# A gated cross-attention and FP4 feed-forward block: filled tiles on TensorE, values for four quads at once, and a new order of all parts

**Trace summary.** The page is one execution under the profiler, slowest core; times in us unless marked ns, Lnnn a source line. Parts: engine busy times, 40 slices in busy tenths (PEclk is TensorE's granted clock), DMA queues, the critical chain, the costliest instruction groups (busy, mean ns, idle before and its releaser), DMA issues. The chain is left out here.

```text
span 2038.2 us, 50187 instructions
## 1 busy us (share of the span) xinstructions
PE 1930.9 (95%) x18360; PEld 1682.5 (83%) x18360; DVE 1817.0 (89%) x3118; ACT 1240.5 (61%) x2772; POOL 1273.5 (62%) x1740
## 2 busy tenths in 40 slices
PE   1579999999999999999999999999999999999996
PEld 1457888888888888888888888888888888888875
DVE  6248999999999999999999999999999999999986
ACT  1356666666666666666666666666666666666541
POOL 2236766766676667667666766676676667666541
PEclk9689999999999999999999999999999999999997
DMA  2566556655655565566556545655564565456300
GB/s 86 111 132 124 112 111 121 123 115 111 127 119 111 118 126 118 111 121 123 113 113 123 123 110 117 127 115 113 121 123 115 112 126 121 108 118 117 64 22 21
DMA packets 206468, 226.31 MB, mean 111 GB/s; under 512 B 27280, under 2 KB 193680, under 8 KB 193936
## 3 DMA queue, kind: packets, MB, share of 16 engines
q1 hardware_dynamic: 199696, 221.53, 52.3%
q10 hardware_dynamic: 6528, 1.57, 0.4%
HBM read 154.34 MB, written 67.11 MB: 109 GB/s over the span
## 5 line engine op out<-in xcount | busy, mean ns | idle before, releaser
L874 PE MATMUL ring<-wguT,xqT 128*128 128x512 f32 (+1 forms) x2304 | 553.1, 384 | 2.3 <-DVE xqT L694 2.3
L874 PEld LDWEIGHTS ring<-wguT,xqT 128*128 128x128 f32 x2304 | 410.4, 189 | 65.5 <-DVE xqT L694 3.1
L874 PE MATMUL ring<-wdT,hqT 128*128 128x256 f32 (+1 forms) x2304 | 331.6, 293 | 6.8 <-DVE hqT L694 6.8
L584 ACT ACTIVATE pr<-st_bank 128x512 f32<-128x512 f32 x512 | 309.8, 605 | 36.2 <-PE st_bank L937 33.6
L750 DVE TENSOR_REDUCE mneg<-s_bank 128x8 f32<-128x1024 f32 x256 | 306.6, 1198 | 27.2 <-PE s_bank L967 27.0
L874 PEld LDWEIGHTS ring<-wdT,hqT 128*128 128x128 f32 (+1 forms) x2304 | 291.9, 190 | 25.4 <-DVE hqT L694 7.3
L462 POOL TENSOR_TENSOR h<-u,yh 128x192 f32<-128x192 f32 x128 | 85.7, 669 | 226.2 <-DVE u L734 226.0
L937 PE MATMUL st_bank<-qs,ks 99*128 99x128 bf16 x2048 | 202.3, 221 | 15.6 <-DMA qs<-mT 7.7
L458 POOL TENSOR_TENSOR h<-u,yh 128x512 f32<-128x512 f32 x128 | 193.4, 1511 | 27.2 <-DVE u L729 18.2
L937 PEld LDWEIGHTS st_bank<-qs,ks 99*128 99x128 bf16 x2048 | 142.3, 98 | 53.7 <-issue 23.4
L466 POOL TENSOR_SCALAR qx_s<-qx_amax 128x32 f32<-128x32 f32 x64 | 101.8, 1591 | 123.8 <-DVE qx_amax L671 123.8
(11 more groups left out here) (126 smaller groups left out, 4519.4 us busy)
## 6 DMA issues: line engine op xcount, KB each, us to landing
ks<-k_scr SPq DMA_DIRECT2D x384, 128.0 KB, 7.3
q_scr<-qparts SPq DMA_DIRECT2D x384, 64.0 KB
k_scr<-kparts SPq DMA_DIRECT2D x384, 64.0 KB
qs<-q_scr SPq DMA_DIRECT2D x64, 384.0 KB, 4.8
x_in<-in_x_dram SPq DMA_DIRECT2D x64, 256.0 KB, 2.9
c_in<-in_ctx_dram SPq DMA_DIRECT2D x64, 256.0 KB, 8.6
qs<-q_scr SPq DMA_DIRECT2D x64, 256.0 KB, 5.5
x<-in_x_dram SPq DMA_DIRECT2D x64, 256.0 KB, 2.7
```

The source lines that it names most:

```text
L584: nc.scalar.activation(pr[:, n % PR_BUFS], st_bank[:].rearrange("p (h t) -> p h t", h=4), ACT.Exp).then_inc(p_ready, 1)
L874: ins = pe.matmul(dst, lhs[a][k], rhs[b][k], start=(k == 0 and i == 0), stop=(k == n - 1 and i == 2))
```

**Starting point.**

| what | value |
|---|---|
| median of three executions | 2037.91 us |
| the profiled execution, and its span | 2040.05 us, 2038.2 us |
| TensorE matmul busy (PE) | 1930.9 us, 95% |
| VectorE busy (DVE) | 1817.0 us, 89% |
| ScalarE busy (ACT) | 1240.5 us, 61% |
| GpSimd busy (POOL) | 1273.5 us, 62% |
| DMA queue of the transfers, share of 16 engines | 52.3%; in all 226.31 MB |
| PE from the down product of one group to that of the next (started 1020.00 and 1049.50 us) | 29.50 us |
| PE busy in the first 100 us, the next 100, and the last 138 | 35.84, 80.56, and 45.68 + 41.43 + 27.37 us |
| three products of 256 columns over 256 rows, twice (keys: 12 matmuls, started 1002.89, next part 1004.36) | 1.47 us |

**Reference program.**

```python
Q, K, V = layernorm(x) @ W_q.T + b_q, ctx @ W_k.T + b_k, ctx @ W_v.T + b_v      # 16 heads of 16
x = x + tanh(g_xattn) * (softmax(Q K^T / 4) V @ W_o.T + b_o)
# fp4(t): blocks of 16 along the last axis, scale = max|t| / 6, each value rounded to the nearest of
# 0, 0.5, 1, 1.5, 2, 3, 4, 6 times the scale, then scaled back; all in float32
a = fp4(layernorm(x))
hidden = silu(a @ fp4(w_gate).T) * (a @ fp4(w_up).T)
x = x + tanh(g_ffn) * (fp4(hidden) @ fp4(w_down).T)
```

**Change tried.** The last tile of the down product has 64 of 128 rows. It is now filled: the high part of the hidden values stands in rows 0 to 63 and once more in rows 64 to 127, the weights' high part in rows 0 to 63 and their low part in rows 64 to 127, so two matmuls of 128 rows do what three of 64 rows did. ScalarE writes the second copy. The row maxima's parts are padded with zeros from 48 to 128 columns for their transpose. The values product is issued once for the four quads of a sequence, in place of twice for two. The first norm is written over its input, the context has one buffer in place of two, the probabilities five in place of three. The order of the parts is new on all engines and on the DMA queue, and the last group's store moves from nine iterations behind to eight. The cut diff (the orders of ScalarE and GpSimd, all of VectorE's but a stretch, the bank order, the setup and renamed semaphores are left out):

```diff
-DEPTH = 9
+DEPTH = 8
...
-PR_BUFS = 3
+PR_BUFS = 5
...
-        c_in = sb("c_in", [P, 2, BATCHES, D])
+        c_in = sb("c_in", [P, BATCHES, D])
...
-        xn = sb("xn", [P, BATCHES, D])
...
-        mparts = sb("mparts", [P, BATCHES, MAX_ROWS, HEADS], BF16)
+        mparts = sb("mparts", [P, BATCHES, P // HEADS, HEADS], BF16)
...
+                    b = ring[:, len(tiles) % 4, :].rearrange("p (k t) -> p k t", k=2)[0:rows_, 0:n]
+                    hi = wdT[0][0:rows_, k:k + n, :]
+                    lo = wdT[1][:, k:k + n, :] if rows_ == P else wdT[0][LAST:P, k:k + n, :]
+                    tiles.append(([(hi, b)], [(lo, hi, b)],
...
             def load_x(g):
-                wait_from(sp, xn_ready, 2 * (g - 1))
+                wait_from(sp, xnT_ps, g - 1)
                 sp.dma_start(x_in[:, g % 2], x_g[g]).then_inc(x_loaded[g % 2], 16)
 
             def load_c(g):
-                wait_from(sp, cT_ps, g - 1)
-                sp.dma_start(c_in[:, g % 2], c_g[g]).then_inc(ctx_loaded[g % 2], 16)
+                wait_from(sp, cT_ps, g)
+                sp.dma_start(c_in[:], c_g[g]).then_inc(ctx_loaded, 16)
...
             for it in range(ITERS):
-                if (g := group(it, 9)) is not None:
-                    store(g)
-                if (g := group(it, 5)) is not None:
-                    load_residual(g)
                 if (g := group(it, 2)) is not None:
-                    send_q(g, 0)
-                if (g := group(it, 2)) is not None:
-                    send_k(g, 0)
-                if (g := group(it, 2)) is not None:
-                    send_q(g, 1)
+                    send_k(g, 1)
+                if (g := group(it, 0)) is not None:
+                    load_c(g)
                 if (g := group(it, 2)) is not None:
                     send_q(g, 2)
                 if (g := group(it, 2)) is not None:
-                    send_k(g, 1)
+                    send_k(g, 2)
                 if (g := group(it, 0)) is not None:
                     load_x(g)
-                if (g := group(it, 2)) is not None:
-                    send_k(g, 2)
+                if (g := group(it, 8)) is not None:
+                    store(g)
                 if (g := group(it, 2)) is not None:
                     load_ops(g)
-                if (g := group(it, 0)) is not None:
-                    load_c(g)
+                if (g := group(it, 4)) is not None:
+                    load_residual(g)
+                if (g := group(it, 1)) is not None:
+                    send_q(g, 0)
+                if (g := group(it, 1)) is not None:
+                    send_q(g, 1)
+                if (g := group(it, 1)) is not None:
+                    send_k(g, 0)
...
+                if c == 2:
+                    nc.scalar.activation(hqT[0][LAST:P, KF - 1, :], hidden_psum(c, KF - 1, 1)[0:LAST, 0], ACT.Identity).then_inc(hqT_hi, 1)
...
-                wait_from(act, pv_ps, (n - PR_BUFS) // 2 + 1)
+                wait_from(act, pv_ps, (n - PR_BUFS) // 4 + 1)
...
-                    low_part(xnT, XNT, xnT_hi, xnT_lo, g)
...
-                    aggregate(stats, mv, ln1, ln1_scale, g)
...
+                if (g := group(it, 6)) is not None:
+                    gate_A(g, 1)
+                if (g := group(it, 1)) is not None:
+                    low_part(xnT, XNT, xnT_hi, xnT_lo, g)
                 if (g := group(it, 7)) is not None:
                     quantise_h(g, 8)
                 if (g := group(it, 5)) is not None:
                     quantise_x(g, 0)
                 if (g := group(it, 7)) is not None:
                     quantise_h(g, 9)
+                if (g := group(it, 3)) is not None:
+                    row_max(g, 2)
                 if (g := group(it, 5)) is not None:
                     quantise_x(g, 2)
-                if (g := group(it, 6)) is not None:
-                    gate_A(g, 1)
                 if (g := group(it, 5)) is not None:
                     quantise_x(g, 3)
-                if (g := group(it, 1)) is not None:
-                    low_part(cT, CT, cT_hi, cT_lo, g)
+                if (g := group(it, 6)) is not None:
+                    gate_C(g, 1)
                 if (g := group(it, 5)) is not None:
                     quantise_x(g, 4)
...
+                dst = bank(DN)[:, b * D:(b + 1) * D]
+                for part in range(2):
+                    pe.matmul(dst, hqT[part][:, KF - 1, b * SEQ:(b + 1) * SEQ], wdT[0][:, KF - 1, :], start=(part == 0), stop=False)
+                lhs = [[t[:, k, b * SEQ:(b + 1) * SEQ] for k in range(KF - 1)] for t in hqT]
+                rhs = [[t[:, k, :] for k in range(KF - 1)] for t in wdT]
+                product(dst, lhs, rhs, False).then_inc(down_ps, 1)
...
-                pe.transpose(pv_bank[0:MAX_ROWS * HEADS, 0:SEQ // 2].bitcast(BF16), mparts[:, b].rearrange("p t h -> p (t h)"),
+                pe.transpose(pv_bank[:, 0:SEQ // 2].bitcast(BF16), mparts[:, b].rearrange("p t h -> p (t h)"),
                              identb[:]).then_inc(mT_ps, 1)
...
-            def values(g, pair):
-                b = pair // 2
-                pe.wait_ge(p_ready, 8 * g + 2 * pair + 2)
-                if pair == 0:
+            def values(g, b):
+                pe.wait_ge(p_ready, 8 * g + 4 * b + 4)
+                if b == 0:
                     wait_from(pe, oT_ready, 2 * g)
                     pe.wait_ge(mT_ready, 2 * g + 2)
-                if pair == 2:
+                else:
                     pe.wait_ge(oT_ready, 2 * g + 1)
                     if g + 1 < GROUPS:
                         pe.wait_ge(mT_ready, 2 * g + 3)
-                for q in (2 * pair, 2 * pair + 1):
-                    q4 = q % 4
+                for q4 in range(4):
                     for i in range(4):
                         ins = pe.matmul(pv_bank[32 * i:32 * i + 32, q4 * SEQ:(q4 + 1) * SEQ],
-                                        va[:, g % VA_BUFS, b, 4 * q4 + i, :], pr[:, (8 * g + q) % PR_BUFS, i, :], start=True, stop=True)
+                                        va[:, g % VA_BUFS, b, 4 * q4 + i, :], pr[:, (8 * g + 4 * b + q4) % PR_BUFS, i, :], start=True, stop=True)
                 ins.then_inc(pv_ps, 1)
```

More of the change, by code:

```diff
@@ L147, in flamingo_block @@
         x_loaded = [sem(f"x_loaded{i}") for i in range(2)]
-        ctx_loaded = [sem(f"ctx_loaded{i}") for i in range(2)]
+        ctx_loaded = sem("ctx_loaded")
         ln1 = sem("ln1")
@@ L271, in weight_tiles @@
             tiles = []
-            for i, (w, src) in enumerate(((wqT, x_in[:, 0]), (wkT, x_in[:, 1]), (wvT, c_in[:, 0]), (woT, c_in[:, 1]))):
+            for i, (w, src) in enumerate(((wqT, x_in[:, 0]), (wkT, x_in[:, 1]), (wvT, c_in[:]), (woT, wo_in))):
                 b = ring[:, i, :].rearrange("p (k t) -> p k t", k=KD)
-                tiles.append((lambda part, w=w: w[part][:], b, P,
+                tiles.append(([(w[0][:], b)], [(w[1][:], w[0][:], b)],
                               [(b[:, k, t * P:(t + 1) * P], src[:, t, k * P:(k + 1) * P]) for k in range(KD) for t in range(KD)],
@@ L280, in weight_tiles @@
                     b = ring[:, len(tiles) % 4, :]
-                    tiles.append((lambda part, k=k, col=col, w=w: wguT[part][:, k, col:col + w], b[:, 0:w], P,
+                    hi, lo = (wguT[part][:, k, col:col + w] for part in range(2))
+                    tiles.append(([(hi, b[:, 0:w])], [(lo, hi, b[:, 0:w])],
                                   [(b[:, t * P:(t + 1) * P], gu[:, col // P + t, k * P:(k + 1) * P]) for t in range(w // P)],
@@ L306, in _ @@
                 sp.dma_start(x_in[:, i], rows(w)).then_inc(w_loaded, 16)
-            for i, w in enumerate((w_v, w_o)):
-                sp.dma_start(c_in[:, i], rows(w)).then_inc(w_loaded, 16)
+            sp.dma_start(c_in[:], rows(w_v)).then_inc(w_loaded, 16)
+            sp.dma_start(wo_in, rows(w_o)).then_inc(w_loaded, 16)
             gu = gu_in.rearrange("p (t d) -> p t d", d=D)
@@ L503, in _ @@
                     product_C(g, 0)
+                if (g := group(it, 5)) is not None:
+                    block_scale(qx, xq_steps, g)
+                if (g := group(it, 6)) is not None:
+                    product_A(g, 1)
+                if (g := group(it, 6)) is not None:
+                    product_C(g, 1)
+                if (g := group(it, 1)) is not None:
+                    split_1(qf, qparts, q_split, g, qf_ready)
         @block.scalar
@@ L511, in _ @@
             nc.scalar.activation(xnT[0][:, :, 0:P], bv_t[:].unsqueeze(2).broadcast_to([P, KD, P]), ACT.Identity).then_inc(bias_v, 1)
-            for n, (dst, psum, rows_, _, _) in enumerate(weight_tiles()):
+            for n, (highs, _, _, _) in enumerate(weight_tiles()):
                 act.wait_ge(w_ps, n + 1)
-                nc.scalar.activation(dst(0)[0:rows_], psum[0:rows_], ACT.Identity).then_inc(w_hi, 1)
+                for hi, psum in highs:
+                    nc.scalar.activation(hi, psum, ACT.Identity).then_inc(w_hi, 1)
```

(120 more changed lines are left out.)

167 lines of the change are left out of this document (52 added, 115 removed).

**Predicted.** TensorE bounds the kernel before, VectorE the changed one at about 28.3 us a group; 64 groups times 1.2 us saves 77 us, the pipeline ends about 5, giving 1957 us from 2038, range 1928 to 1995 us.

**After the run.** Change in run time: +2.1%.

The changed kernel took 2083.41 us (median of four executions, 2076.63 to 2085.43), the kernel before beside it 2039.16 us: a ratio of 1.0209, 95% interval 1.0197 to 1.0221. It is slower by 2%.

The account below looks back on a forecast made before the run.

Parts of the forecast that it names:

- TensorE sets the pace before the change: Steady part of the kernel before: TensorE never idle, 29.50 us a group, 64 groups making 1888 of 2038 us.
- The sizes of TensorE's savings: Per group: down product 0.84 us less, fewer values visits 0.5, filled maxima transposes 0.3 to 0.4; TensorE needs about 27.8.
- VectorE becomes the limit at about 28.3 us: Steady part after the change: VectorE's 27.7 us of work a group plus remaining waits and small gaps set about 28.3 us.
- The change takes nothing off: VectorE's work, busy 375.73 of 400 us before, was taken to stay at 27.7 us a group.
- The single context buffer and the later transfer issues have most of a group's time to hide in, so I price them at nothing: One context buffer and later DMA issues were taken to cost nothing, with DMA 58% busy.
- The strongest way to the other side: Late context loads, scales or exponentials stall a closed loop 2 us a group: 30.3 us, about 2085 us; slower given 0.04.
- The shallower pipeline should give about 5 us at the ends: Filling and draining the pipeline were expected to take about 5 us less in all.

Follow-up runs that it names:

- the fills alone: The kernel before, order and buffers kept, with only the down tile filled and the maxima's transpose padded: 1971.29 us, ratio 0.9674.
- the split loads: The changed kernel with the three query loads issued ahead of the output store and the six key loads left behind it: 1990.80 us, ratio 0.9773.

**Why the prediction was wrong.**

**The main cause.** 1957 us were forecast and 2083.41 measured. The changed kernel is slower because its new DMA issue order puts the output store, which waits for the last result of an earlier group, in front of the nine loads of a group's queries and keys (the operand loads). In the kernel before, the queue waited as long at its store, 6.8 us a group, but the operand loads were already out: they left at 1014.88 us, directly behind the last key part, and the store at 1026.44. After the change the queue stood 6.7 us a group in front of the store with the loads behind it, the first scores came 14.3 us after the start of the result's instruction, and TensorE waited for the keys in every group, 2.03 us in one of them. The residual load stands behind the same store and held GpSimd 3.4 us a group. With three of the nine loads put back ahead of the store and nothing else touched, both waits were gone and the kernel took 1990.80 us in place of 2083.41, faster than before by 2.3%. The converse holds too: the kernel before with only its store moved ahead of its loads took 2402.12 us (one execution) in place of 2037.62. The Trainium skill, "DMA: Bandwidth & Descriptors", section "Anatomy of one DMA — SWDGE (gpsimd) path", states that DMA engines don't wait on semaphores, and that any such wait happens on the issuing sequencer before dispatch. The trace agrees: nothing was issued from 1017.9 to 1024.1 us, though the last key part had been sent by 1017.4.

**Point by point.**

- "TensorE sets the pace before the change": right. It was busy 400 of 400 us, and shortening two of its tiles in the unchanged order moved the period from 29.50 to 28.33 us.
- The sizes of TensorE's savings: right. A down product was forecast at 2.08 us and took 2.02; the fills were forecast at 1.1 to 1.2 us a group and brought 1.17 (1971.29 us with the fills alone). Merging the values products was forecast to save 0.5 us a group. A block of four quads takes 1.01 us in place of two of 0.58, so 16 matmuls are 0.43 us and each block adds 0.15; the entry costs 0.12 more (four transposed scores take 0.32 us ahead of a 32-column tile and 0.20 otherwise). That is 0.27 for each of two blocks saved, 0.54 a group. TensorE's work of about 27.8 us was forecast; with the split loads it is busy 389.89 of 400 us at a period of 28.58, that is 27.9. The Trainium skill, "TensorEngine Tiling (Array Packing)", section "Key Properties", says that a change of the tiling mode drains TensorE, and the 0.12 us ahead of a 32-column tile agrees.
- "VectorE becomes the limit at about 28.3 us": right in kind, once the transfers are out of the way (28.58 us, VectorE 97% busy). In the changed kernel as it is, it never came to that.
- "The change takes nothing off" VectorE, 27.7 us a group: it put something on. VectorE was busy 28.67 us a group in the changed kernel, with the same number of instructions, and 27.82 with the split loads.
- "The single context buffer and the later transfer issues have most of a group's time to hide in, so I price them at nothing": **this is the step that failed**, for the transfer issues. Most of a group was not free. The operand loads take 12 to 13 us from the first issue to the last landing, the queue executes its waits in order, and the result that the store waits for is the last thing that VectorE gives for a group. The read that was missing is a comparison of what each queue entry waits for with what stands behind it. The queue's own waits in the trace of the kernel before, between 400 and 1600 us, show how long it stands at the store:

```profile
SPq L342 <- DVE x L782: 279.6, 41, 6.9
```

  For the context buffer the price held: no context load ranks among the long waits of the changed kernel.
- The strongest way to the other side was a closed loop with 2 us of stalls a group, 28.3 + 2 = 30.3 us, at 2085 us. A closed loop it was, but it was named with late context loads, scales and exponentials, not with the store and the loads behind it, and given a chance of 4%. That its time nearly came out is in part luck: the 30.25 us measured are 28.67 of VectorE's work and 1.58 of its waiting.
- "The shallower pipeline should give about 5 us at the ends": it did not at the start. The first result came at 239.9 us in place of 229.1, 10.8 us later, and with the split loads at 238.2; the rest of the 45 us lies between first and last result (1840.3 us in place of 1805.7).

**Why it can't be mended by moving the store back alone.** With all nine loads ahead of the store the kernel took 2204.27 us. The 12 KB of row maxima, issued 5 us after the first load, then took 8.2 us to be there, and TensorE waited 2.74 us for them; where the loads leave behind them, it had them within 3.95. In the order before, there are 5.8 us between their issue (1026.36) and their use (1032.19), and the loads, issued by 1019.0 and landing a median of 7.3 us after their issue, are through by then. So the new order has two deadlines a few microseconds apart: loads issued late miss the first scores, loads issued early come with late maxima. Halving the burst met both, whether by moving three loads (1990.80 us) or by leaving four out (1987.75 us).

**What stays open.** Of the 10.8 us lost in filling the pipeline no run names the cause. How the loss divides between the late keys and the late residual is not shown: each run without the one wait was without the other, or had the keys later still. Nor is it shown alone why VectorE's same instructions took 0.85 us a group less with the split loads. The changed order with its store still nine groups behind wasn't tried, nor were the fills in the order before together with merged values.

**What to carry to other kernels.**

Read a DMA queue as an engine with a fixed order: for each entry, what does it wait for, and which latency-critical entries stand behind it? A store of a late result belongs behind the loads for the next stage, unless those loads would fall on a small transfer that has a deadline of its own; then split the burst. When a change brings a sure local gain and a new order, run the local part alone: here it was worth 3.3%, and the rest of the change, the new order above all, took 5.4 points (ratio 0.9674 to 1.0209).

**What the runs showed of the hardware that was not expected.**

- A 12 KB transfer issued on ScalarE's queue took 8.2 us until TensorE could use it, with 1.5 MB of loads issued on SyncE's queue in the 5 us before it. With the loads issued 1.3 us behind it, 3.95 us sufficed; with loads issued 0.2 us behind it (the kernel before with its store moved) it took 6.4. A queue of its own did not protect it.
- A TensorE wait can cost more than its length: after 3.65 us of idleness twelve matmuls took 2.91 us in place of 1.61, at a granted clock of 0.50 over the next 2.8 us. After a gap of 2.74 us in the kernel with all loads ahead of the store, twelve took 2.91 at 0.50 as well. After the 2.03 us gap of the changed kernel the clock stayed at 1.00 and the next twelve took 1.66.
- GpSimd's bias addition took 2677 ns on average before and 1353 ns after, with the same operands. It had run beside VectorE's scaling of h by its reciprocals (1.7 us, two operands in SBUF), and then ran beside maxima read from PSUM. In return VectorE's scaling of xn went from 679 to 1299 ns: it took 1.51 us where it ran beside a GpSimd product and 0.69 where that product was all but over, and 693 ns on average with the split loads. The Trainium skill, "SBUF — State Buffer", section "Who interferes with whom", says that a VectorE instruction with two SBUF inputs contends with a GpSimd instruction that reads SBUF, and the trace agrees; no run isolates it. It is part of why VectorE's busy time grew from 1817.0 to 1877.5 us with the same number of instructions.
